# Selective scan of a Mamba block: scan operands and result in PSUM, driven terms and a quarter of the C products on GpSimd, states unrolled

**Trace summary.** The page is one execution under the profiler, slowest core; times in us unless marked ns, Lnnn a source line. Parts: engine busy times, 40 slices in busy tenths (PEclk is TensorE's granted clock), DMA queues, the critical chain, the costliest instruction groups (busy, mean ns, idle before and its releaser), DMA issues.

```text
span 1111.0 us, 16023 instructions
## 1 busy us (share of the span) xinstructions
PE 909.4 (82%) x5562; PEld 698.3 (63%) x5562; DVE 561.8 (51%) x1560; ACT 257.0 (23%) x561; POOL 256.5 (23%) x259
## 2 busy tenths in 40 slices
PE   6816666879999699959979996798799769879993
PEld 5513333549999479925659985576499647646662
DVE  2679999743333522153442216472522247567764
ACT  0353222101111033312111112021111132224441
POOL 0000000022221144213024423000244100026872
PEclk9957787869999699975689996998899968879997
DMA  7380000345773748610327730402277300616852
GB/s 215 76 342 0 0 0 0 129 178 210 276 263 133 277 137 304 226 37 1 150 93 267 265 134 13 110 10 124 96 249 275 114 0 1 233 57 220 284 186 70
DMA packets 39104, 159.86 MB, mean 144 GB/s; under 512 B 13679, under 2 KB 18414, under 8 KB 29448
## 3 DMA queue, kind: packets, MB, share of 16 engines
q1 hardware_dynamic: 29096, 148.04, 38.1%
q0 software_dynamic: 9952, 11.13, 3.2%
HBM read 150.82 MB, written 18.64 MB: 153 GB/s over the span
## 4 chain that ended last, share of the span: by engine, by line
PE 65%; DVE 18%; DMA 5%; ACT 5%; issue 4%; SPq 1%; POOL 1%; DVEq 1%; POOLq 0%; ACTq 0%
PE PY L1156 14%; PE PH L1139 11%; PE PH L1144 7%; PE PH L411 4%; PE PH L1425 4%; DVE arena L689 3%; PE PH L625 2%; PE PY L1603 2%; DVE arena L704 2%; PE PH L1845 2%; DMA arena<-moe_outputs 2%; PE PY L1625 2%; DVE X L1095 2%; PE PH L1434 1%; ACT arena L1509 1%
## 5 line engine op out<-in xcount | busy, mean ns | idle before, releaser
L1156 PE MATMUL PY<-arena,hT 128*128 128x192 f32 x1050 | 195.4, 334 | 2.9 <-DVE hT L1455 2.6
L1156 PEld LDWEIGHTS PY<-arena,hT 128*128 128x128 f32 x1050 | 168.2, 190 | 24.1 <-issue 16.0
L1065 POOL DMA_INDIRECT moe_outputs<-out_rows,rows_of_blk x99 | 100.7, 1017 | 234.2 <-DVE out_rows L1173 173.5
L1139 PE MATMUL PH<-XGT,arena 128*128 128x128 f32 x1056 | 136.7, 280 | 9.1 <-DVE XGT L1131 4.0
L1139 PEld LDWEIGHTS PH<-XGT,arena 128*128 128x128 f32 x1056 | 126.8, 194 | 13.6 <-issue 11.4
L625 PE MATMUL PH<-arena,ident 128*128 128x296 f32 x192 | 82.8, 572 | 53.2 <-DVE arena L697 53.1
L1057 POOL DMA_INDIRECT XIN<-moe_inputs,rows_of_blk x99 | 101.2, 1022 | 94.5 <-DVE rows_of_blk L992 49.9
L461 POOL TENSOR_TENSOR rstd<-var_eps,minus_half 128x5 f32<-128x5 f32 x13 | 15.4, 1186 | 463.1 <-DVE var_eps L430 266.2
L625 PEld LDWEIGHTS PH<-arena,ident 128*128 128x128 f32 x192 | 44.5, 255 | 91.9 <-DVE arena L697 81.0
L411 PE MATMUL PH<-ones_b 128*128 128x512 bf16 x294 | 95.1, 474 | 0.6 <-ACT xT L501 0.6
L1173 DVE COPY out_rows<-PY 128x192 f32<-128x192 f32 x54 | 19.3, 357 | 142.9 <-PE PY L1156 142.9
(11 more groups left out here) (296 smaller groups left out, 1323.8 us busy)
## 6 DMA issues: line engine op xcount, KB each, us to landing
arena<-in_m_w SPq DMA_DIRECT2D x37, 1152.0 KB, 5.5
arena<-in_m_w SPq DMA_DIRECT2D x17, 1729.0 KB, 7.6
arena<-in_m_w SPq DMA_DIRECT2D x29, 771.0 KB, 4.7
arena<-in_m_w SPq DMA_DIRECT2D x17, 1251.0 KB, 8.2
arena<-bc_rows SPq DMA_DIRECT2D x4, 2368.0 KB, 16.7
arena<-moe_outputs SPq DMA_DIRECT2D x10, 480.0 KB, 4.0
arena<-in_patches SPq DMA_DIRECT2D x3, 640.0 KB, 6.5
moe_outputs<-zeros POOLq DMA_DIRECT2D x1, 1920.0 KB, 14.5
```

What stands on the lines that cost most here:

```text
L1065: p.indirect_dma_start(out=YD, out_offset=bass.IndirectOffsetOnAxis(rows_of_blk[:, b:b + 1], 0), in_=out_rows[:, s, :], in_offset=None, bo ...
L1139: pe.matmul(PH[:, banks[i], q * P:(q + 1) * P], up_weight(j, s, pair, i, q), XGT[:, s, 0, :], start=(q == 0), stop=False, skip_group_check ...
L1156: last = pe.matmul(PY[:, s % 2, 0:D], HID[:, s, m, :], down_weight(j, w, m), start=(m == 0), stop=(m == CHUNKS[j] - 1))
```

**Starting point.**

| What | Value |
|---|---|
| Median of three runs | 1113.55 us (1110.06 to 1114.83) |
| The profiled execution's own time | 1112.83 us |
| Its span in the profile | 1111.0 us |
| TensorE, matmul busy | 909.4 us (82%) |
| VectorE (DVE) busy | 561.8 us (51%) |
| ScalarE (ACT) busy | 257.0 us (23%) |
| GpSimd (POOL) busy | 256.5 us (23%) |
| Mean TensorE clock granted, share of full speed | 0.86 |

**Reference program.**

```python
def attn0(x, g_mamba, w_in, conv_w, conv_b, w_xproj, w_dt, b_dt, A_log, D_skip, w_out, ...):
    residual = x                                   # [16, 37, 192]
    xz = rms(x, g_mamba) @ w_in
    x_s, z = jnp.split(xz, 2, axis=-1)             # 384 channels each
    xc = silu(conv_b + causal_conv4(x_s, conv_w))
    params = xc @ w_xproj
    B_coef, C_coef, log_dt = params[..., :16], params[..., 16:32], params[..., -1:]
    dt = jax.nn.softplus(log_dt @ w_dt + b_dt)
    A_bar = jnp.exp(dt[..., None] * -jnp.exp(A_log))           # 16 states per channel
    Bu = dt[..., None] * B_coef[:, :, None, :] * xc[..., None]

    def step(hst, inp):
        Ab, bu, c = inp
        hst = Ab * hst + bu
        return (hst, jnp.einsum('bds,bs->bd', hst, c))
    _, ys = jax.lax.scan(step, h0, (A_bar, Bu, C_coef))        # over the 37 steps of a sequence
    y = (ys + xc * D_skip) * silu(z)
    x = residual + y @ w_out
    ...                                            # a mixture of experts follows
```

**Change tried.** The driven terms go to GpSimd, with three buffers. Of every four states, the second (`by_pool`) has its product with C on GpSimd too; that state's scan result goes to SBUF, where GpSimd reads it. The coefficients lie in PSUM. The other three states' scan results go to PSUM, in one buffer. Scans, VectorE's products, the gating and the waits of TensorE are by halves of 296 tokens. The sum over the states moves to two other PSUM banks, one buffer for all chunks, so that a chunk's sum starts after the gating of the chunk before. The gating of a chunk is put behind the first scan of the next. The output matmuls all run at the end. All 48 states are written out with no hardware loops. B and C are loaded in four groups of four states. The zeros of the coefficient buffers are written after dt is final, since the banks serve dt's steps before.

```diff
--- before.py
+++ after.py
@@ -305,8 +305,8 @@
         SP_L, a1 = view(a1, [NC_I, N])
         SP_E, SP_D = DTX, YT
         assert a1 <= ARENA
-        BU, a_ = view(a_, [2, N])
-        HS, a_ = view(a_, [2, N])
+        BU, a_ = view(a_, [3, N])
+        HS, a_ = view(a_, [N])
         HC, a_ = view(a_, [2, N])
         assert a_ <= ARENA
 
@@ -533,37 +533,38 @@
             link(v, v.tensor_copy(X[:, NT - 1, :], PY[:, 2, 0:D]))
 
 
-        def ysum(c):
-
-            return halves(1 - c % 2)
+        ysum = [PY[:, 2, 0:HF], PG[:, 0:HF]]
+        HPS = PY[:, 0:2, 0:HF]
 
         diag_D = XR.rearrange("p t d -> p (t d)")[:, 0:NC_I * P].rearrange("p (c n) -> p c n", n=P)
         DTP = [halves(1), halves(0), PY[:, 0:2, 0:HF]]
 
-        def first_states(c, s):
-            return c == 0 and isinstance(s, int) and s < 2
-
-        def states(eng, c, end, step, bufs=2):
-
-            if c > 0:
-                blocks(eng, 0, end, step, bufs)
-                return
-            eng.wait_ge(sem("bc_in0"), 32)
-            for s in range(2):
-                step(s, s)
-            blocks(eng, 2, DS // 2, step, bufs)
-            eng.wait_ge(sem("bc_in1"), 32)
-            blocks(eng, DS // 2, end, step, bufs)
+        BG = 4
+
+        def by_pool(q):
+
+            return q % BG == 1
+
+        def products_v(q):
+
+            return 2 * (q - (q + BG - 2) // BG)
+
+        def half_cols(h):
+            return slice(h * HF, (h + 1) * HF)
+
+        def bc_there(eng, q):
+            if q < DS and q % BG == 0:
+                eng.wait_ge(sem(f"bc_in{q // BG}"), 32)
 
         def mamba_sp(sp):
 
             sp.wait_ge(sem("params_moved"), 1)
             sp.dma_start(bc_dram, PAR[0:2 * DS, :]).then_inc(sem("bc_stored"), 16)
             sp.wait_ge(sem("bc_stored"), 16)
-            for g in range(2):
-                for first in (g * DS // 2, DS + g * DS // 2):
-                    rows = bc_dram[first:first + DS // 2, :].unsqueeze(0).to_broadcast([P, DS // 2, N])
-                    sp.dma_start(BC[:, first:first + DS // 2, :], rows).then_inc(sem(f"bc_in{g}"), 16)
+            for g in range(DS // BG):
+                for first in (g * BG, DS + g * BG):
+                    rows = bc_dram[first:first + BG, :].unsqueeze(0).to_broadcast([P, BG, N])
+                    sp.dma_start(BC[:, first:first + BG, :], rows).then_inc(sem(f"bc_in{g}"), 16)
 
         def mamba_pe(pe):
             turn_pe(pe, 0, 0, XR)
@@ -596,12 +597,10 @@
                     last = pe.matmul(o, w_dt[32:33, c * P:(c + 1) * P], PAR[32:33, h * HF:(h + 1) * HF],
                                      start=True, stop=True)
                 last.then_inc(sem("dt_ready"), 1)
-            def mamba_out(c):
-
-                if c == 0:
-                    pe.wait_ge(sem("dt_final"), NC_I)
+            def mamba_out(c, tiles):
+
                 pe.wait_ge(sem("y_gated"), c + 1)
-                for t in range(NT):
+                for t in tiles:
                     last = pe.matmul(ytile(t), YT[:, c, t * P:t * P + ROWS[t]], w_out0[:, c, :],
                                      start=(c == 0 and t % 2 == 0), stop=(c == NC_I - 1), skip_group_check=True)
                 if c == NC_I - 1:
@@ -610,25 +609,26 @@
             pe.wait_ge(sem("diag_ready"), 1)
 
             for c in range(NC_I):
-                if c < 2:
-                    pe.wait_ge(sem("dt_final"), c + 1)
-                else:
-                    pe.wait_ge(sem("y_gated"), c - 1)
-                o = [ysum(c)[:, h, :] for h in range(2)]
+                if c > 0:
+                    pe.wait_ge(sem("y_gated"), c)
+                o = ysum
                 for h in range(2):
                     pe.matmul(o[h], diag_D[:, c, :], XC[:, c, h * HF:(h + 1) * HF], start=True, stop=False,
                               skip_group_check=True)
-                with pe.Fori(0, DS // 2) as i:
-                    for k in range(2):
-                        pe.wait_ge(sem("hc_ready"), i * 2 + (c * DS + k + 1))
-                        for h in range(2):
-                            last = pe.matmul(o[h], ident[:, :], HC[:, k, h * HF:(h + 1) * HF], start=False, stop=True,
-                                             skip_group_check=True)
-                        last.then_inc(sem("y_summed"), 1)
-                if c == 1:
-                    mamba_out(0)
-            for c in range(1, NC_I):
-                mamba_out(c)
+                for q in range(c * DS, (c + 1) * DS):
+                    for h in range(2):
+                        if by_pool(q):
+                            pe.wait_ge(sem("hc_pool"), q // BG + 1)
+                        else:
+                            pe.wait_ge(sem("hc_ready"), products_v(q) + 1 + h)
+                        pe.matmul(o[h], ident[:, :], HC[:, q % 2, half_cols(h)], start=False, stop=True,
+                                  skip_group_check=True).then_inc(sem("y_summed"), 1)
+            for c in range(2):
+                mamba_out(c, range(4))
+            pe.wait_ge(sem("y_gated"), NC_I)
+            for c in range(2):
+                mamba_out(c, [4])
+            mamba_out(2, range(NT))
 
         def mamba_v(v):
             v.wait_ge(sem("weights1"), NLOAD[1])
@@ -636,7 +636,6 @@
             two_norms_v(v, 0, 1e-5, 1e-6)
             turn_v(v, 0, g_mamba)
             apply_v(v, 1, X, XN, True)
-            v.memset(AB[:, :, :], 0.0).then_inc(sem("ab_zeroed"), 1)
             for c in range(NC_I):
                 v.wait_ge(sem("xz_ready"), c + 1)
                 v.tensor_copy(XS[:, c, :, 3:].rearrange("p (h b) t -> p h b t", h=2),
@@ -673,62 +672,45 @@
                 link(v, v.tensor_tensor(SP_L[:, c, :], SP_L[:, c, :], SP_D[:, c, :], ALU.subtract))
                 v.tensor_tensor(DT[:, c, :], SP_L[:, c, :], DT[:, c, :], ALU.add).then_inc(sem("dt_final"), 1)
             v.wait_ge(sem("dt_final"), NC_I)
-
+            for k in range(2):
+                last = v.memset(halves(k).rearrange("p h (b t) -> p h b t", t=T)[:, :, :, 0:1], 0.0)
+            last.then_inc(sem("ab_zeroed"), 1)
 
             for c in range(NC_I):
                 v.tensor_tensor(DTX[:, c, :], DT[:, c, :], XC[:, c, :], ALU.mult).then_inc(sem("dtx"), 1)
-            scans = [HS[:, 0, :], HS[:, 1, :], XIN.rearrange("p s d -> p (s d)")[:, 0:N],
-                     out_rows.rearrange("p s d -> p (s d)")[:, 0:N]]
-
-            def scan(c, s, k):
-                q = s + c * DS
-                if not (c == 0 and isinstance(s, int) and s < 4):
-                    v.wait_ge(sem("hc_ready"), q - 3)
+            def scan(q):
+                bc_there(v, q)
                 v.wait_ge(sem("ab_ready"), q + 1)
                 v.wait_ge(sem("bu_ready"), q + 1)
-                v.tensor_tensor_scan(scans[k], AB[:, k % 2, :], BU[:, k % 2, :], 0.0, ALU.mult, ALU.add)\
-                    .then_inc(sem("scanned"), 1)
-
-            def times_c(c, s, k):
-                q = s + c * DS
-                v.wait_ge(sem("scanned"), q + 1)
-                if not first_states(c, s):
-                    v.wait_ge(sem("y_summed"), q - 1)
-                v.tensor_tensor(HC[:, k % 2, :], scans[k], BC[:, bass.ds(s + DS, 1), :].rearrange("p a n -> p (a n)"),
-                                ALU.mult).then_inc(sem("hc_ready"), 1)
-
-            def drive(c, s, k):
-                q = s + c * DS
-                if not first_states(c, s):
-                    v.wait_ge(sem("scanned"), q - 1)
-                v.tensor_tensor(BU[:, k % 2, :], DTX[:, c, :], BC[:, bass.ds(s, 1), :].rearrange("p a n -> p (a n)"),
-                                ALU.mult).then_inc(sem("bu_ready"), 1)
-
-            for c in range(NC_I):
-                def step(s, k):
-                    drive(c, s + 2, k % 2)
-                    scan(c, s + 1, (k + 1) % 4)
-                    times_c(c, s, k)
-
-                v.wait_ge(sem("dtx"), c + 1)
-                if c == 0:
-                    v.wait_ge(sem("bc_in0"), 32)
-                drive(c, 0, 0)
-                drive(c, 1, 1)
-                scan(c, 0, 0)
-                if c == 0:
-                    for s in range(2):
-                        step(s, s)
-                    blocks(v, 2, 6, step, 4)
-                    v.wait_ge(sem("bc_in1"), 32)
-                    blocks(v, 6, DS - 2, step, 4)
-                else:
-                    blocks(v, 0, DS - 2, step, 4)
-                scan(c, DS - 1, 3)
-                times_c(c, DS - 2, 2)
-                times_c(c, DS - 1, 3)
-                v.wait_ge(sem("y_summed"), (c + 1) * DS)
-                v.tensor_tensor(two(YT[:, c, :]), ysum(c), two(SZ[:, c, :]), ALU.mult).then_inc(sem("y_gated"), 1)
+                if by_pool(q) and q >= BG:
+                    v.wait_ge(sem("hc_pool"), q // BG)
+                for h in range(2):
+                    if not by_pool(q) and q > 0:
+                        v.wait_ge(sem("hc_ready"), products_v(q) - 1 + h)
```

(55 more changed lines are left out.)

**Forecast.** VectorE was taken to bound the kernel where the change acts, with GpSimd second. Savings of 35 - 3 + 5 - 2 = 35 us gave a forecast of 1078 us, range 1068 to 1092 us.

**Effect.** Faster: a run takes 3.6% less time than it did.

| | Before | After |
|---|---|---|
| Median time, us | 1113.35 (4 runs, 1110.06 to 1114.83) | 1072.80 (4 runs, 1066.65 to 1080.30) |
| Ratio of after to before | | 0.9643, 95% interval 0.9569 to 0.9717 |
| The profiled execution, us | 1112.83 | 1080.30 |
| Span in the profile, us | 1111.0 | 1078.5 |
| VectorE (DVE) busy, us | 561.8 | 525.9 |

The change saves 40.6 us by the medians. The stage that it touches became 36.8 us shorter in the two profiles. The profile after is of the slowest of its four runs.

A forecast was written before the change was run, and what follows sets the result against it.

The forecast's parts named there:

- Pitch of VectorE: VectorE in the stage of 48 states: 1.92 us for each state against 2.65 before, saving 35 us.
- Duration of a GpSimd operation: GpSimd in the stage: 1.32 us for 592 elements, so five operations for four states take 6.6 us, below VectorE's 7.7.
- No large mutual slowing: VectorE beside GpSimd in the stage: reading at most one tensor from SBUF per VectorE operation, they hardly slow each other.
- the other side: Case where GpSimd and VectorE slow each other: GpSimd product 2.4 us, a state 3.0 us, time about 1125 us.
- TensorE's pace: Sums over the states: parts of the stage may run at TensorE's speed, near 2.0 us a state at half clock; costs 3 us.
- Gain between the chunks: Gating between chunks hides behind the next scan, where VectorE waited before; 5 us gained.
- Serial start and output matmuls: Before the first scan (zeros, coefficient, first driven term on GpSimd) and two more output matmuls at the end: 2 us lost.
- the sum of 35: Whole kernel: total predicted saving in us, 35 - 3 + 5 - 2.

**Why the prediction was right, and which terms were off.**

**The main cause.** The kernel became 40.6 us faster, 1113.35 to 1072.80, because VectorE, which bounds the stage of 48 states, was rid of the driven terms and of every fourth product with C. Its pitch, the time from one state to the next where it does not wait, fell from 2.65 to 1.89 us, and the stage from 134.8 to 98.1 us. With both pieces of work put back on VectorE and all else of the change kept, the stage took 134.8 us again and the kernel 1115.26 us, beside 1111.20 for the kernel before (ratio 0.9986 to 1.0068). With the driven terms alone put back it took 1105.79 us and the stage 125.6, and with the products alone 1078.90 and 103.2. So the driven terms carry most of the gain: moved without the products they shorten the stage by 31.6 us, and the quarter of the products takes 5.1 us more off it. Moved without the driven terms, the products take off 9.2 us.

**Pitch of VectorE: right.** The prediction put a half scan (296 of the 592 tokens) at 0.68 us and a half product at 0.37, 1.92 us for a state and 35 us saved. The timeline shows 0.67 and 0.37 us, 7.57 us for four states, 1.89 each: 48 x 0.76 = 36 us.

**Duration of a GpSimd operation: mis-sized.** The prediction scaled it to 1.32 us from a row of 888 elements in 1976 ns; the rows of 592 elements took 1.44 to 1.47 us, 9 to 11% more. One row at another width gave no fixed part. Five operations took 7.07 of the 7.57 us of four states, not 6.6. It cost VectorE no pitch: with GpSimd relieved of its products, the pitch rose to 2.08 us, by VectorE's added work alone. The Trainium skill, "GPSIMD Engine Reference", section 3.1, has 4497 ns for a `tensor_tensor` of 2048 float32 elements; from this I estimate 1.30 us for 592, and the trace's 1.44 decides.

**No large mutual slowing, since each VectorE operation reads at most one tensor from SBUF: right, and it is what the change rests on.** In the changed kernel a scan reads its coefficients from PSUM and its driven term from SBUF. A pair of half scans then cost 1.34 us beside GpSimd's work, and the same 1.34 us with all work back on VectorE and GpSimd idle. With only the coefficients moved from PSUM to SBUF, so that a scan reads two tensors there, a half scan's row rose from 760 to 1355 ns, the pitch with its waits from 1.99 to 2.93 us, and the kernel took 1122.22 us, slower than before (ratio 1.0057 to 1.0184, from two runs). Two reads from SBUF alone do not explain this: the kernel before had them, with GpSimd idle, and a whole scan cost 1.30 us. By the Trainium skill, "SBUF — State Buffer", section "Who interferes with whom", a VectorE instruction with two SBUF inputs contends with a GpSimd instruction that reads SBUF, and one with at most one SBUF input, outside the perf modes that use two ports, does not. Both halves of that agree with these runs, at 1355 against 760 ns for a half scan's row and at 1.34 us for a pair with and without GpSimd's work.

The prediction named mutual slowing as the way to the other side, with a GpSimd product of 2.4 us, 3.0 us for a state and about 1125 us; its own terms, 48 x 0.35 us longer, 5 us gained and 2 lost, give 1127. The run with the coefficients in SBUF came near in state and time, but not by that term: GpSimd's operations took only 1.69 to 1.81 us, and it was VectorE's scans that stretched.

**TensorE's pace, 3 us: near in size, its cause in part open.** VectorE waited 4.1 us for TensorE after the change, against 1.0 in the kernel with all products on VectorE, 3.1 us more. Before the gating that waited 1.06 us, a half's sum came only every 0.99 us (TensorE's rows start at 147.04 and 148.03), 1.98 us for a state, above VectorE's 1.89, at a granted clock of 0.65; at the end of the stage it came every 0.50 us (179.46 to 179.96), at 1.00. So the low pace stood in part of the stage, as the prediction had it. TensorE also stood idle for 18.3 us in all until a product of GpSimd was there, and then had to catch up. The granted clock in the three chunks was 0.75, 0.84 and 0.89, against 0.86, 0.90 and 0.95 in the kernel with all products on VectorE. How the 3.1 us divide between clock and late product was not tried.

**Gain between the chunks, 5 us: right only as part of a balance.** The gating was to hide behind the next scan. With all work on VectorE, that engine's waits on TensorE fell from 5.6 to 1.0 us, 4.6 us gained; in the changed kernel 4.1 us of waits were left. The reshaping as a whole (halves, PSUM, late gating, written-out states) was worth nothing by itself: the stage took 134.8 us before, and 134.8 with all work on VectorE. What the late gating gave, the halves took, 0.11 us for each state or 5.3 us in all. Its parts were not tried one by one.

**Serial start and output matmuls, 2 us: near.** From dt's last steps to the first scan the time was 10.4 us in both profiles (73.09 to 83.45 after, 66.93 to 77.38 before), so the start cost nothing on balance. Two driven terms left VectorE there, 1.4 us, but one dt-times-x product, which reads two tensors from SBUF, took 2.00 us beside GpSimd's first driven term, where the others took about 0.76. From the last gating's end to the final addition it was 4.1 us against 2.5, 1.6 more, as the output matmuls now all run at the end.

**What the sum did not hold.** The median fell by 40.6 us, 5.6 more than the sum of 35, while the profiles' spans fell by 32.5. The spans add up so: the first scan began 6.1 us later (83.45 us after, 77.38 before), the stage took 36.8 us less, the way to the final addition 1.6 more, and everything behind that addition 3.4 less (892.9 us after, 896.3 before, one execution of each). The last part is code that the change does not touch. It took 890.5 to 892.6 us in three of the other changed kernels and 900.0 in the fourth, and why the kernel before took longer there stays open. For the late start, the windows from 30 to 60 us (busy times of TensorE, its weight loads, VectorE, ScalarE, GpSimd, then the granted clock, DMA share and GB/s) show the difference, first before and then after:

```profile
30.00:60.00 30.00, 22.30 (x78) 14.15 (x76) 16.32 (x29) 13.45 (x19) 0.00 (x0) 0.86 0.43 113
```

```profile
30.00:60.00 30.00, 24.86 (x73) 15.87 (x73) 15.50 (x29) 8.46 (x12) 0.03 (x1) 0.76 0.26 62
```

The granted clock there was 0.86 before and 0.76 after, in matmuls that the change does not touch. In the other kernels, whose code up to there is that of the changed one, it was 0.94 (coefficients in SBUF), 0.90 (driven terms back on VectorE), 0.81 (all products back there) and 0.76 (all work back there), and dt's last steps began at 67.1, 67.0, 69.4 and 72.8 us, against 73.1 in the changed kernel and 66.9 before. The same code thus started its scans up to 6 us apart from one execution to another. That is chance, and a reason to compare the stage, not two spans.

**What to carry to other kernels.**

Where VectorE's rows in a stage stand back to back, count its microseconds for one period, move operations until the next engine is nearly as full, and expect the difference times the count: here 0.76 us times 48. Before work goes to GpSimd beside VectorE, put all but one input of the VectorE operations that take most of the time into PSUM; here the same split with one more input of the scans in SBUF turned 3.6% faster into 1.2% slower. Look at the duration of rows as well as at idle time, since that loss shows in no wait.

**What the runs showed of the hardware beyond what was expected.**

- The contention stretches both sides, and each only as long as they meet. One dt-times-x product with two SBUF inputs took 2005 ns beside GpSimd's first driven term, where its two fellows took 756 and 767. With the driven terms on VectorE, GpSimd's product took a mean of 1860 ns instead of 1435. With the coefficients in SBUF, GpSimd's driven terms took 1687 instead of 1468 while half scans took 1355 instead of 760.
- A half scan that reads its coefficients from PSUM and writes PSUM took 760 ns, and one that writes SBUF 755. The place of the result made no difference.
